# The first feed-forward product of layer 0: one fp32 product or three fp32r products on rounded parts

### Which function is being tuned?

```python
def _L0_ffn_ref(hidden_states, gate_w, up_w, down_w, expert_weight, ln_gamma, ln_beta):
    ...
    residuals = hidden_states
    logits = jnp.einsum('bsh,he->bse', hidden_states, gate_w)
    routing_weights, selected_experts = jax.lax.top_k(logits, TOPK)
    h = jnp.einsum('bsh,hi->bsi', residuals, up_w)       # 512 -> 2048
    h = jnp.square(jax.nn.relu(h))
    shared_out = jnp.einsum('bsi,ih->bsh', h, down_w)    # 2048 -> 512
    moe_out = _mock_fused_moe(hidden_states, selected_experts, routing_weights, expert_weight)
    y = shared_out + moe_out
    ...
...
x = x + _L0_xattn_ref(_layernorm(x, axis=-1), ctx_1024, ...)
x = x + _L0_attn_ref(_layernorm(x, axis=-1), ...)
x = x + _L0_ffn_ref(_layernorm(x, axis=-1), ...)
...
```

### What does the change do?

The up matrix is split, column block by column block, into its value rounded to fp32r (ScalarE) and the remainder (VectorE), and so is xnT, once. Each up product becomes three: rounded times rounded, rounded times remainder, remainder times rounded. The rounded blocks lie in buffers that are free by then (two in the attention output, the rest in a ring of four in the expert matrix's place), the remainders over the up matrix itself, the parts of xnT in the value matrix's place. Blocks 0 and 1 are split ahead of the loop; block i + 2 after the relu and the square of block i. TensorE waits for each block's split.

```diff
@@ -751,6 +751,8 @@
 
     def __init__(self, nc, ctx, finished):
         self.t = Tiles(nc, ctx, "layer0", finished)
+        with ExitStack() as early:
+            self.heads_high = Tiles(nc, early, "layer0").sb("heads_high", [P, 8, HC, P], F32R)
         self.heads = self.t.sb("heads", [P, H, S])
         with ExitStack() as early:
             self.ctx_hl = Tiles(nc, early, "layer0").sb("ctx_hl", [P, NT, 2 * CD], F32R)
@@ -758,12 +760,20 @@
             e = Tiles(nc, early, "layer0")
             e.sb("ctx_hl_ahead", [P, NT - 2, 2 * CD])
             self.query_xnT = e.sb("query_xnT", [P, HC, S])
-        self.rows_w, self.wide_w = self.t.sb("rows_w", [P, H, HID]), self.t.sb("wide_w", [P, HC, H * D])
+        self.rows_w = self.t.sb("rows_w", [P, H, HID])
+        with ExitStack() as early:
+            self.wide_low = Tiles(nc, early, "layer0").sb("wide_low", [P, HC, H * D], F32R)
+        self.wide_w = self.t.sb("wide_w", [P, HC, H * D])
         self.wo_loaded = [self.t.sem(f"wo_loaded{i}") for i in range(4)]
 
     def allocate_rest(self):
         sb, sem = self.t.sb, self.t.sem
-        self.key_w, self.value_w = sb("key_w", [P, HC, HID]), sb("value_w", [P, HC, HID])
+        with ExitStack() as early:
+            self.key_high = Tiles(self.t.nc, early, "layer0").sb("key_high", [P, 4, HC, P], F32R)
+        self.key_w = sb("key_w", [P, HC, HID])
+        with ExitStack() as early:
+            self.xnT_parts = Tiles(self.t.nc, early, "layer0").sb("xnT_parts", [P, 2, HC, S], F32R)
+        self.value_w = sb("value_w", [P, HC, HID])
         self.xnT = sb("xnT", [P, HC, S])
         self.bo, self.rows_loaded = sb("bo", [1, HID]), sem("rows_loaded")
         self.wk_loaded, self.wv_loaded = sem("wk_loaded"), sem("wv_loaded")
@@ -1052,6 +1062,12 @@
         with ExitStack() as ctx2:
             t = Tiles(nc, ctx2, "ffn0a", c["finished"])
             relu, hT = t.sb("relu", [P, 2, S]), buffers.heads
+            up_lo = buffers.wide_low
+            xnT_hi, xnT_lo = buffers.xnT_parts[:, 0], buffers.xnT_parts[:, 1]
+            up_rounded, up_split, x_rounded, x_split = map(t.sem, ("up_rounded", "up_split", "x_rounded", "x_split"))
+
+            def up_hi(i):
+                return buffers.heads_high[:, 6 + i] if i < 2 else buffers.key_high[:, i % 4]
             top, route = t.sb("top", [P, QT, 8]), t.sb("route", [P, QT])
             up_ps, expert_ps = t.psum("up_ps", [P, 2, CH]), t.psum("expert_ps", [P, QT, HID])
             y_ps, gate_ps = t.psum("y_ps", [P, QT, HID]), t.psum("gate_ps", [P, QT, E])
@@ -1092,12 +1108,15 @@
                 last.then_inc(gate_done, 1)
                 for i in range(NI + 1):
                     if i < NI:
-                        if i % 4 == 0:
-                            pe.wait_ge(up_loaded[i // 4], 16)
+                        pe.wait_ge(x_split, 1)
+                        pe.wait_ge(up_split, i + 1)
                         at_least(pe, relu_done, i - 1)
                         for k in range(HC):
-                            last = nc.tensor.matmul(up_ps[:, i % 2, 0:S], up[:, k, i * P:(i + 1) * P], xnT[:, k, :],
-                                                    start=(k == 0), stop=(k == HC - 1))
+                            high, low = up_hi(i)[:, k, :], up_lo[:, k, i * P:(i + 1) * P]
+                            nc.tensor.matmul(up_ps[:, i % 2, 0:S], high, xnT_hi[:, k, :], start=(k == 0), stop=False)
+                            nc.tensor.matmul(up_ps[:, i % 2, 0:S], high, xnT_lo[:, k, :], start=False, stop=False)
+                            last = nc.tensor.matmul(up_ps[:, i % 2, 0:S], low, xnT_hi[:, k, :], start=False,
+                                                    stop=(k == HC - 1))
                         last.then_inc(up_done, 1)
                     if i > 0:
                         if (i - 1) % 4 == 0:
@@ -1114,10 +1133,23 @@
                 for q in range(QT):
                     ahead.scales(nc, act, q)
                     ahead.copy(nc, act, q)
+                act.wait_ge(ahead.copied, QT)
+                nc.scalar.activation(xnT_hi, xnT[:], ACT.Copy).then_inc(x_rounded, 1)
+
+                def round_up_weights(i):
+                    act.wait_ge(up_loaded[i // 4], 16)
+                    act.wait_ge(*((ahead.rows_done, QT) if i < 2 else (gate_done, 1)))
+                    at_least(act, up_done, i - 3)
+                    nc.scalar.activation(up_hi(i), up[:, :, i * P:(i + 1) * P], ACT.Copy).then_inc(up_rounded, 1)
+
+                round_up_weights(0)
+                round_up_weights(1)
                 for i in range(NI):
                     act.wait_ge(up_done, i + 1)
                     at_least(act, h_done, i - 1)
                     nc.scalar.activation(relu[:, i % 2, :], up_ps[:, i % 2, 0:S], ACT.Relu).then_inc(relu_done, 1)
+                    if i + 2 < NI:
+                        round_up_weights(i + 2)
                 closing.scales(nc, act)
 
             @block.vector
@@ -1130,8 +1162,17 @@
                     instruction.then_inc(chain, 1)
                     dve.wait_ge(chain, steps[0])
 
+                def split_up_weights(i):
+                    dve.wait_ge(up_rounded, i + 1)
+                    nc.vector.tensor_tensor(up_lo[:, :, i * P:(i + 1) * P], up[:, :, i * P:(i + 1) * P], up_hi(i).bitcast(F32),
+                                            ALU.subtract).then_inc(up_split, 1)
+
                 for q in range(QT):
                     ahead.add_and_norm(nc, dve, q)
+                dve.wait_ge(x_rounded, 1)
+                nc.vector.tensor_tensor(xnT_lo, xnT[:], xnT_hi.bitcast(F32), ALU.subtract).then_inc(x_split, 1)
+                split_up_weights(0)
+                split_up_weights(1)
                 dve.wait_ge(gate_done, 1)
                 for q in range(QT):
                     then_wait(nc.vector.max(top[:, q, :], gate_ps[:, q, :]))
@@ -1140,6 +1181,8 @@
                     dve.wait_ge(relu_done, i + 1)
                     nc.vector.tensor_tensor(hT[:, i, :], relu[:, i % 2, :], relu[:, i % 2, :],
                                             ALU.mult).then_inc(h_done, 1)
+                    if i + 2 < NI:
+                        split_up_weights(i + 2)
                     if i in (4, 5):
                         then_wait(nc.vector.tensor_scalar(y[:, i - 4, :], expert_ps[:, i - 4, :],
                                                           route[:, i - 4:i - 3], None, ALU.mult))
```

### What does the profiler show before the change?

One profiled execution on the slowest core, in us unless ns is written; L12 is line 12 of the kernel. 1 busy time (PEld: TensorE's weight loads), 2 busy tenths in 40 slices (PEclk: granted clock), 3 DMA queues, 4 the chain that ended last, 5 costly groups with the idle time before them and its releaser, 6 DMA issues. The chain is left out here.

```text
span 1809.4 us, 32655 instructions
## 1 busy us (share of the span) xinstructions
PE 1681.6 (93%) x10484; PEld 1307.5 (72%) x10484; DVE 1173.7 (65%) x2760; ACT 1158.7 (64%) x2331; POOL 442.5 (24%) x334
## 2 busy tenths in 40 slices
PE   7899999999999999999989999979999999986667
PEld 6588888888888888888875846457777777543344
DVE  5767777667777677777630521566777777518986
ACT  5788888788888788888850411136666666526834
POOL 1111211112122121221200000025545564510830
PEclk9999999999999999999999999989999999986558
DMA  5300000000000000000026033032222222540000
GB/s 202 101 1 7 6 3 6 6 3 6 6 3 6 6 3 6 6 3 3 4 97 243 1 125 143 16 89 69 70 67 73 71 68 64 196 153 30 1 1 12
DMA packets 54418, 89.41 MB, mean 49 GB/s; under 512 B 9633, under 2 KB 19369, under 8 KB 53682
## 3 DMA queue, kind: packets, MB, share of 16 engines
q1 hardware_dynamic: 53746, 87.65, 15.8%
q10 hardware_dynamic: 576, 0.52, 0.1%
HBM read 60.88 MB, written 0.52 MB: 34 GB/s over the span
## 5 line engine op out<-in xcount | busy, mean ns | idle before, releaser
L344 PE MATMUL cross_pc_ps<-layer_ctx_hl,cross_pt_hi 128*128 128x512 f32 x1024 | 369.8, 401 | 1.5 <-DVE cross_pt_lo L586 1.4
L669 POOL TENSOR_TENSOR cross_squares<-cross_squares 64x512 f32<-64x512 f32 x128 | 165.6, 1293 | 735.5 <-ACT cross_squares L451 735.5
L346 PE MATMUL cross_pc_ps<-layer_ctx_hl,cross_pt_lo 128*128 128x256 f32 x1024 | 286.7, 280 | 0.0
L603 DVE CUSTOM_DVE_ANT_0 cross_probs<-cross_s_ps,cross_rrms 128x512 f32<-128x512 f32 x256 | 166.7, 689 | 121.5 <-ACT cross_rrms L463 118.2
L586 DVE TENSOR_TENSOR cross_pt_lo<-cross_t_ps,cross_pt_hi 128x512 fp32r<-128x512 f32 x256 | 177.1, 692 | 102.0 <-ACT cross_pt_hi L481 95.2
L1972 DVE TENSOR_REDUCE cross_chunk_max<-cross_ps 128x1 f32<-128x512 f32 (+1 forms) x256 | 172.2, 686 | 85.8 <-PE cross_ps L1567 83.8
L344 PEld LDWEIGHTS cross_pc_ps<-layer_ctx_hl,cross_pt_hi 128*128 128x128 f32 x1024 | 192.7, 188 | 46.1 <-ACT cross_pt_hi L481 1.6
L481 ACT ACTIVATE cross_pt_hi<-cross_t_ps 128x512 fp32r<-128x512 f32 x256 | 152.2, 595 | 110.5 <-PE cross_t_ps L333 110.5
L1719 ACT ACTIVATE cross_probs<-cross_ps 128x512 f32<-128x512 f32 x256 | 145.6, 596 | 85.2 <-PE cross_ps L1597 78.8
L346 PEld LDWEIGHTS cross_pc_ps<-layer_ctx_hl,cross_pt_lo 128*128 128x128 f32 x1024 | 193.4, 189 | 4.1
L470 ACT ACTIVATE cross_probs<-cross_probs,cross_negmax 128x512 f32<-128x512 f32 x256 | 182.9, 715 | 1.9 <-DVE cross_rowsum L615 1.9
(11 more groups left out here) (395 smaller groups left out, 3493.2 us busy)
## 6 DMA issues: line engine op xcount, KB each, us to landing
cross_stacks<-cross_k_hi SPq DMA_DIRECT2D x256, 64.0 KB, 2.0
cross_stacks<-cross_k_lo SPq DMA_DIRECT2D x128, 64.0 KB, 2.0
queries_wq<-in_wq SPq DMA_DIRECT2D x4, 1024.0 KB, 7.1
queries_raw<-in_ctxT SPq DMA_DIRECT2D x8, 512.0 KB, 5.3
queries_raw<-in_ctx SPq DMA_DIRECT2D x8, 512.0 KB, 4.3
layer_rows_w<-in_wo SPq DMA_DIRECT2D x4, 1024.0 KB, 9.0
layer_wide_w<-in_wq_s SPq DMA_DIRECT2D x4, 1024.0 KB, 13.0
layer_rows_w<-in_wo_s SPq DMA_DIRECT2D x1, 4096.0 KB
```

The source lines that it names most:

```text
L344: nc.tensor.matmul(pc_ps[:, q, :], pt_hi[:, q, cols], ctx_hl[:, tile, :], start=(tile == 0), stop=False)
L346: last = nc.tensor.matmul(pc_ps[:, q, 0:CD], pt_lo[:, q, cols], ctx_hl[:, tile, 0:CD], start=False, stop=(tile == NT - 1))
L603: nc.vector.tensor_tensor_reduce(out=probs[:, ch, q, :], in0=s_ps[:, q, :], in1=rrms[:], scale=1.0, scalar=LOWEST, op0=ALU.mult, op1=ALU.m ...
L669: nc.gpsimd.tensor_tensor(squares[:, 0, :], squares[:, 0, :], squares[:, 1, :], ALU.add).then_inc(added, 1)
```

### What were the times without the change?

| | before |
|---|---|
| measured, median of 3 | 1811.12 us |
| profiled execution, its own time | 1811.09 us |
| its span in the trace | 1809.4 us |
| busy over the span: TensorE, VectorE, ScalarE, GpSimd | 1681.6, 1173.7, 1158.7, 442.5 us |
| from 1096 to 1136 us (the up loop): TensorE, VectorE, ScalarE busy | 40.00, 9.36, 5.96 us of 40.00 |
| granted TensorE clock from 1076 to 1096 us, and from 1096 to 1136 us | 0.91, 1.00 |
| last three records of the expert product | from 1094.67 us, 1.45 us |
| second expert product (8 records) | 3.68 us from 1092.44 us |
| input tile xnT complete (second copy, 0.60 us from 1090.88 us) | 1091.48 us |
| a ScalarE pass over 128x512 that rounds to fp32r (cross_pt_hi) | 595 ns |
| a VectorE pass over 128x512 that leaves the remainder in fp32r (cross_pt_lo) | 692 ns |

### Faster or slower?

New time over old: 0.9977, so close to no change.

The changed kernel takes 1807.42 us (median of 12 runs, 1803.55 to 1811.04), the kernel before took 1811.47 us over its 12 runs (1809.37 to 1812.86). The ratio is 0.9977, with a 95% interval of 0.9968 to 0.9986: 4.05 us faster by the medians, and between 2.5 and 5.8 us by the interval. The profiled execution took 1806.17 us, its span is 1804.5 us.

The account below looks back on a forecast made before the run. The prediction took TensorE to set the pace of the up loop: 1811.1 - 4.5 for cheaper products + 0.4 for the change of format = 1807.0 us, range 1804.5 to 1810.0.

Parts of the forecast that it names:

- The price of a product: Up loop: each fp32r product of 256 columns takes 0.12 us, twelve 1.44 us, read from later products of the same shape.
- The change of format: Up loop: switching between fp32 and fp32r once a round may give back 0.3 to 0.5 us in all.
- the products' gain: Up loop: twelve fp32r products replace four fp32 ones, 1.44 for 1.72 us; a round falls 0.28 us, sixteen 4.5 us.
- The work given to ScalarE and VectorE: Up loop: extra passes stay off TensorE's path, ScalarE 0.98 us and VectorE 1.12 us against a round of 2.30 us.
- The way to a slower kernel that was named: Up loop: relu, rounding, subtraction and semaphores close late, rounds take 2.8 us, kernel ends near 1815 us; slower given 0.08.
- The split ahead of the loop: Before the up loop: splitting the input and first two weight tiles fits under the second expert product's 3.7 us.
- Earlier by the whole gain.: After the up loop: the closing rows and the next stage start earlier by the whole gain.

Follow-up runs that it names:

- two products a block: Changed kernel without the product of rounded weights with the input's remainder, eight fp32r products a block, all passes kept; 1803.03 us, ratio 0.9947 to the kernel before.
- one product a block: Changed kernel with only rounded times rounded, four fp32r products a block, all passes of ScalarE and VectorE kept; 1793.09 us, ratio 0.9897 to the kernel before.

### Why was the prediction right?

Three fp32r products on rounded parts took the place of one fp32 product in the up loop of layer 0's feed-forward; the time went from 1811.47 to 1807.42 us (ratio 0.9977, 0.9968 to 0.9986). The forecast was 1807.0 us, between 1804.5 and 1810.0.

- **The main cause.** TensorE streams the products of a block in less time: twelve fp32r products of 256 columns at 0.119 us, 1.43 us, in place of eight fp32 records at 0.215 us, 1.72 us. A round falls from 2.58 to 2.29 us, and the loop from 42.13 to 37.37 us, 4.76 us. That this stream sets the round is shown by taking products away: with eight fp32r products a block the round was 1.80 us, with four it was 1.33 us in the plain rounds. With four fp32 products (eight records) again, but all rounding, subtraction and waits kept, it was 2.58 us, and the stage from the first expert product on took 52.63 us, as long as before the change. The Trainium skill, page "FP8 and Floating Point Precision", section "TensorE Precision Notes", says that true fp32 makes four passes through the array. The traces come near it, with 3.6 in place of four: a product of 256 columns takes 0.43 us in fp32 and 0.119 us in fp32r, so that three in place of one leave 3/3.6 = 0.83 of the time (1.43/1.72).
- **The price of a product** was read from fp32r products of the same shape in a later stage, 0.12 us by two starts. It held, 0.119 us. The page "TensorE: Matmul & The Clock Gate" of the Trainium skill, section "Back-to-back issue gap", gives N/2.4 + 2.5 ns as the spacing of an isolated product; the estimate from it for 256 columns is 109 ns. The trace has 119 ns, and the trace decides.
- **The change of format** between fp32 and fp32r was allowed 0.3 to 0.5 us over the loop, without a row to read it from. It cost nothing that the trace shows: 12 x 0.119 + 0.86 = 2.29 us, the whole round. This step missed. Without it the sum was 1811.1 - 4.5 = 1806.6 us.
- **Luck in the number.** The sum forecast a net gain of 4.1 us, and the medians differ by 4.05 us. But the stage gained 4.76 us: the forecast put the products' gain at 4.5 us, since it read 0.12 us for 0.119 us and rounded the round, and took off 0.4 us that was not lost. That the medians came out 0.7 us below the stage's gain is within their interval, and not something that the forecast foresaw.
- **The work given to ScalarE and VectorE** was to lie in TensorE's shadow, and does. Their idle time ahead of the relus and the squares fell from 38.6 to 24.4 us and from 30.6 to 15.2 us, but did not vanish. Doing each subtraction twice, 0.70 us more of VectorE in every round, lengthened only the first round, by 0.30 us. The way to a slower kernel that was named, the chain relu, rounding, subtraction closing late in every round, is refuted by that run. The helpers held TensorE up for more than that only with four fp32r products a block, 1.33 us a round: four rounds took 1.44 to 2.15 us, as VectorE had other work, and the loop's first down product waited 0.62 us.
- **The split ahead of the loop** was to fit under the second expert product. It ended at 1093.89 us, 0.5 us before the loop's first weight load at 1094.40 us. That load came 3.09 us after the start of the second expert product, as in the kernel before.
- **"Earlier by the whole gain."** From the first down product of the other tokens to the start of the next stage it takes 14.9 us before and after, so the closing rows pass the gain on. In the profiles, the stage gives 4.76 us, but the two executions differ outside of it too: the first expert product starts 1.13 us earlier in the profile after (1083.90 against 1085.03 us), and from the start of the next stage to the end it takes 657.8 us in place of 656.8. The two nearly cancel. The interval of the medians' difference, 2.5 to 5.8 us, holds the 4.76 us of the stage, but cannot confirm it to better than 1.7 us; the trace of the stage does.

### What carries over to other kernels?

An fp32 product of 256 columns on TensorE's critical path can be had 17% cheaper as three fp32r products of parts, if the parts can be made elsewhere: work it out from the start-to-start times of both formats at the same shape, then check that rounding and subtracting fit in the new round. Here they took ScalarE 0.62 us and VectorE 0.69 us for each block, in a round of 2.29 us, and prepared two rounds ahead they cost nothing. With twice the subtraction, slack ran out only at the first block that is split inside the loop. A gain of a few microseconds is best judged by the stage in the trace, since the time of this kernel spread over 7.5 us in its 12 runs (1803.55 to 1811.04 us).

### What did the runs show of the hardware that was not expected?

The stages that no kernel changed did not take the same time in each profile. From the start of layer 1's cross attention to the end, and for the last 32 value products of that cross attention:

| | from the next stage to the end | the last 32 value products |
|---|---|---|
| before | 656.8 us | 3.30 us |
| after | 657.8 us | 3.33 us |
| two products a block | 658.6 us | 3.25 us |
| each subtraction twice | 657.8 us | 3.41 us |
| split kept, fp32 products | 653.2 us | 1.94 us |
| one product a block | 653.6 us | 1.94 us |

These value products and the 32 before them, in the timeline of the kernel before:

```profile
1581.42 3.15 PE L1614 MATMUL cross_ps<-cross_probs,cross_v 128*32 128x256 f32 x32
...
1590.36 3.30 PE L1614 MATMUL cross_ps<-cross_probs,cross_v 128*32 128x256 f32 x32
```

and in that of the kernel with the split kept and fp32 products:

```profile
1580.22 3.64 PE L1655 MATMUL cross_ps<-cross_probs,cross_v 128*32 128x256 f32 x32
...
1590.27 1.94 PE L1655 MATMUL cross_ps<-cross_probs,cross_v 128*32 128x256 f32 x32
```

The granted clock goes with it. Of the ten microseconds around the last of these rows and the ten after them, in the view of windows (busy time of TensorE, its weight loads, VectorE, ScalarE and GpSimd, then the granted clock, the DMA share and GB/s), the kernel before shows:

```profile
1592.00:1602.00 10.00, 10.00 (x69) 4.38 (x62) 3.32 (x7) 0.00 (x0) 0.01 (x1) 0.89 0.09 34
1582.00:1592.00 10.00, 9.15 (x86) 4.82 (x82) 0.69 (x1) 4.86 (x10) 5.73 (x5) 0.84 1.05 387
```

and the kernel with the split kept:

```profile
1574.00:1584.00 10.00, 9.28 (x69) 4.85 (x67) 1.09 (x2) 5.15 (x9) 5.01 (x4) 0.72 1.00 416
1584.00:1594.00 10.00, 9.15 (x106) 5.15 (x105) 0.69 (x1) 4.74 (x9) 3.76 (x3) 0.94 1.01 372
1594.00:1604.00 10.00, 9.93 (x28) 3.38 (x20) 3.32 (x7) 0.00 (x0) 0.00 (x0) 1.00 0.01 3
```

TensorE was as busy in both around the last row (9.15 us of ten), yet in the kernel before the clock stood at its lower level of 1.2 GHz for part of the stretch, and in the other it was at 2.4 GHz nearly throughout. The second kernel had its stretch at the lower level earlier: its granted clock was 0.72 in the ten microseconds ahead, the first of its three lines, and its products from 1580.22 us took 3.64 us against 3.15 us. Ahead of the last row both wait briefly for ScalarE, in pieces of 0.20 to 0.46 us. So the low stretches lie elsewhere, and are not only fewer. This row accounts for 1.4 us of the 3.6 us by which the two kernels differ from the next stage on; where the rest comes from was not followed.

Where the low stretches fall goes with the kernel more than with the single execution. The mean granted clock over the whole kernel was 0.948 to 0.953 in the ten runs with the split kept and 0.950 to 0.952 in the four with one product a block, but 0.944 to 0.949 in every run of the other four kernels. So the time of these two kernels holds a gain that is not the stage's, and it is the stage that should be compared. What moves these stretches was not tried: a shift of the later stages in time is possible, and so are the numbers that TensorE works on, since the kernel with the split kept multiplies the remainders alone and hands on other values.
